# Transposing A^T in three sets as it lands, and GpSimd's level biases behind x1's second split

## The chip, the cores and the metric

The program runs on the 8 cores of one Trainium2 chip. Each core owns 2 of the 16 batches of the output and repeats the work that all of them need; there is no traffic between cores. The metric is the device time of one execution in microseconds, that of the slowest core. Engines are called by the profile's names: PE (matmuls), PEld (its weight loads), DVE (VectorE), ACT (ScalarE), POOL (GpSimd), SP (SyncE, which issues all DMAs here).

## What is computed

Two residual layers with layer norms, in float32. x has shape (16, 512, 128), adj (512, 512). Cut to what matters:

```python
# layer 1: graph convolution with a symmetric normalisation, two batch norms
A = adj + eye(n)
deg = A.sum(axis=0) + A.sum(axis=1) - diagonal(A)
dinv = rsqrt(deg)
A_hat = A * dinv[:, None] * dinv[None, :]
agg = einsum('nm,bmd->bnd', A_hat, x)
h = relu(batchnorm(agg @ W1.T + b1, g1, be1))
x1 = layernorm(x + batchnorm(h @ W2.T + b2, g2, be2))
# layer 2: 8 Euler steps of a linear graph ODE started at x1 @ fc_in_w.T + fc_in_b
f = alph * 0.5 * (adj @ h - h) + h @ w_eff - h + x0
h = h + f / 8
out = layernorm(x1 + h)
```

## The kernel before

Nodes are tiled into T = 4 tiles of 128. A_T holds the four tiles of A transposed, each 128 x 512; x arrives batch by batch in a ring of four tiles. Float32 products of full precision are made of three passes: each operand is split into a high part (rounded for PE) and a low part (the rest), and PE adds high·high, high·low and low·high (`split_mm`, L1005). So each value that PE multiplies needs a copy of its high part (mostly ACT) and a subtraction for the low part (DVE or POOL). Names ending in _hi and _lo are these parts. Every engine runs its own list in the order of the code; semaphores join them. There is no scheduler: the order is written out by hand.

**The opening.** SP loads the small vectors, the four tiles of A_T, two tiles of x, the weights, then the rest. ACT sums each tile of A_T along its rows as it lands (L474: column sums of A). The other sum needs the tiles transposed: DVE adds tiles 0 to 2 into A_sum (L711), PE transposes the last tile into bank 4 and A_sum into bank 2 (L1099), and DVE reduces both (L719). Three small 128x4 adds give the degree (L722 to L724); ACT takes the root, DVE the reciprocal dinv. DVE splits dinv (L729, L731), ACT and DVE make Ah_hi (L479) and Ah_lo (L736) out of A_T and dinv, POOL adds the identity to each tile's diagonal block (L359) before that; for tile 2 it waits for the degree. PE spreads dinv over a row (`spread`, L1028 and L1029, eight matmuls: two ahead of the first aggregation, six behind it), ACT copies the row to dinv_row, and DVE scales the first aggregate with it (L759). `wake_clock` issues matmuls whose result nobody reads.

**The main loop** takes the 16 batches: aggregation (12 matmuls) and the hidden product (6) on PE, splits and statistics on the others, with the powers of the step matrices made in between. Then batch norms, projection, and P2 = P·P.

**The x1 stage** (some 119 to 138 us). PE transposes y; DVE adds x (L878), takes moments (L884, L889), ACT the root, DVE the reciprocal and the scale (L893, L894). DVE normalises x1 (L900), ACT writes x1_hi (L626), and DVE subtracts it for x1_lo in two halves (L907, `x1_low`). This is done for the core's two batches one after the other. PE transposes x1 (L1202) and multiplies P with it (L1208, L1210, L1214), ACT and DVE split both results (L630, L911 and L633, L915). In the same stretch POOL makes the low parts of P2 (`p2_low`, L420), and the four level biases ZB (`level_bias`: four scalings L426 and one add L429 each), in an order by hand that begins behind the projection's pair 6.

**The levels.** Four times PE multiplies by P2 (48 matmuls of 256 columns), DVE adds the bias of the level (L951, `v_sum`, which waits for that level's ZB) and ACT and DVE split the sum. A layer norm over the output ends the kernel; POOL normalises one tile of it.

Of the kernel before, what the change touches and what calls it, by code (L numbers as in the profile page):

```python
# [42 lines left out]
def gnn_core(nc, x, adj_t, adj, vectors, weights, out):  # L43
# [12 lines left out]
    with ExitStack() as ctx:  # L56
# [118 lines left out]
        def cols(k, n):  # L175
            return small[:, k:k + n]
# [7 lines left out]
        rs_parts = cols(90, 2 * T).rearrange("p (part u) -> p part u", part=2)  # L184
# [70 lines left out]
        F_GROUPS = (3, 0, 1, 2, 4, 5)  # L255

# [74 lines left out]
        def _(pool):  # L331
# [15 lines left out]
            for t in range(T):  # L347

                diag = A_T[:, t, t * P:(t + 1) * P]
                pool.wait_ge(colsum_ready, t + 1)  # L350
                if t < 2:
                    pool.wait_ge(A_sum_ready, 1)
                elif t == 2:
                    pool.wait_ge(A_sum_ready, T - 2)

                    pool.wait_ge(deg_ready, 1)
                else:
                    pool.wait_ge(A_tr, 1)
                pool.tensor_tensor(diag, diag, ident[:], ALU.add).then_inc(eye_added, 1)  # L359
# [75 lines left out]
            pool.wait_ge(o_done, 2 * (PAIRS - 2))  # L435
            level_bias(3)
            p2_low(1)
            p2_low(2)
            level_bias(2)
            p2_low(3)  # L440
            for i in (1, 0):
                level_bias(i)
# [229 lines left out]
        def _(dve):  # L672
# [36 lines left out]
            for t in range(1, T - 1):  # L709
                dve.wait_ge(adj_t_in[t], 16)  # L710
                added = dve.tensor_tensor(A_sum[:], A_T[:, 0] if t == 1 else A_sum[:], A_T[:, t],  # L711
                                          ALU.add).then_inc(A_sum_ready, 1)
                if t > 1:
                    added.wait_op(A_sum_ready, t - 1, GE)
                if t == 1:
                    r_powers(1)

            for part, source in enumerate((bank[4], bank[2])):
                n = linked(dve.reduce_sum(rs_parts[:, part], source.rearrange("p (u q) -> p u q", u=T), AX.X).wait_op(  # L719
                    A_tr, part + 1, GE))  # L720
            dve.wait_ge(dve_link, constants_link)
            cs_link = linked(dve.tensor_tensor(cs_dg, cs, dg1, ALU.subtract).wait_op(colsum_ready, T, GE))  # L722
            n = linked(dve.tensor_tensor(rs, rs_parts[:, 0], rs_parts[:, 1], ALU.add).wait_op(dve_link, n, GE))
            dve.tensor_tensor(deg, cs_dg, rs, ALU.add).wait_op(dve_link, n, GE).then_inc(deg_ready, 1)  # L724
# [4 lines left out]
            n = linked(dve.tensor_copy(dinv_hi, dinv).wait_op(dinv_ready, 1, GE))  # L729

            dve.tensor_tensor(dinv_lo, dinv, dinv_hi.bitcast(F32), ALU.subtract).wait_op(  # L731
                dve_link, n, GE).then_inc(dinv_ready, 1)
            dve.tensor_tensor(X_lo[:, 0], x_tile(0), X_hi[:, 0].bitcast(F32), ALU.subtract).wait_op(
                X0_hi_ready, 1, GE).then_inc(X0_split, 1)
            for t in range(T):
                dve.scalar_tensor_tensor(out=Ah_lo[:, t], in0=A_T[:, t], scalar=dinv[:, t:t + 1],  # L736
                                         in1=Ah_hi[:, t].bitcast(F32), op0=ALU.mult, op1=ALU.subtract).wait_op(
                                             Ah_hi_ready, t + 1, GE).then_inc(Ah_ready, 1)
            dve.tensor_tensor(X_lo[:, 1], x_tile(1), X_hi[:, 1].bitcast(F32), ALU.subtract).wait_op(
# [29 lines left out]
            def row_factor():  # L769

                n = linked(dve.tensor_tensor(c_rs, rs, c_n, ALU.mult).wait_op(dve_link, c_link, GE))
# [225 lines left out]
        def _(pe):  # L997
# [111 lines left out]
            pe.wait_ge(adj_t_in[T - 1], 16)  # L1109
            transposed(bank[4], A_T[:, T - 1])  # L1110
            pe.wait_ge(A_sum_ready, T - 2)
            transposed(bank[2], A_sum)
            r_power(2)
            f_mul(0)
            wake_clock(1)
            pe.wait_ge(deg_ready, 1)
            wake_clock(1)
            pe.wait_ge(dinv_ready, 2)
            spread(bank[5], dinv_hi, dinv_lo, range(1))
            aggregate(0)  # L1120
            spread(bank[5], dinv_hi, dinv_lo, range(1, T)).then_inc(dinv_row_mm, 1)
# [227 lines left out]
```

## Time and profile before

| what | value |
|---|---|
| time before, median of 3 runs | 174.79 us (174.35 to 174.99) |
| the profiled execution | 174.74 us |
| its span on the slowest core (5) | 173.2 us |
| spans of the eight cores | 171.1 to 173.2 us |
| PE busy on core 5 | 162.9 us (94%) |
| DVE, ACT, POOL busy | 122.0, 107.6, 76.5 us |
| share of the chain that ended last | PE 81%, DVE 9%, DMA 4%, ACT 3% |

A span runs from a core's first instruction to its last. The time of an execution is the slowest core's span and what lies around it. Busy shares are means over stages with different limits, so what a stage waits for is read from its own timeline. The chain of waits is followed back from the last instruction: at each step to what released it, or to the instruction before it on its engine. In a timeline, a number in brackets is the idle time of the engine before that instruction, and after the arrow stands what ended it. Matmuls overlap, so PE's pace is read from the distance of their starts.

### The profile page before, as it was taken

To read this page: it belongs to the slowest core of one execution; us is meant where nothing else is said; L and a number is where in the kernel's file an instruction comes from. 1 tells how busy PE (TensorE), PEld (TensorE's weight loads), DVE (VectorE), ACT (ScalarE), POOL (GpSimd) and SP (SyncE) were. 2 spreads that over 40 slices of the span, in tenths; PEclk is the share of its full clock that TensorE was granted. 3 is DMA by queue.
4 is the path that set the end of the run, shared out by engine and by line. 5 is a ranking of instruction groups with operands and counts; after the bars stand their busy time and mean duration, and the time that the engine had idled before them with its cause. 6 is when DMAs were issued, how large, how long until landed. Compare 5 with 4: busy or idle time off the path is not lost.

```text
span 173.2 us, 2553 instructions; the slowest of 8 cores (171.1 to 173.2 us)
## 1 busy us (share of the span) xinstructions
PE 162.9 (94%) x827; PEld 133.7 (77%) x827; DVE 122.0 (70%) x267; ACT 107.6 (62%) x235; POOL 76.5 (44%) x87
## 2 busy tenths in 40 slices
PE   4889999999999999999999999999998999999980
PEld 3787788888888888888665656677678899999980
DVE  3469887896796677658966999958997514235583
ACT  6429558959988888766489999906751312012233
POOL 3141339969899998795500000193896000000001
PEclk9999999999999999999999999999999999999998
DMA  5896222222123200000000000000000000000003
GB/s 91 237 344 208 62 64 62 61 61 61 61 64 95 89 0 2 0 4 0 0 0 0 0 0 0 6 0 0 0 0 4 0 0 0 6 0 0 0 4 121
DMA packets 3901, 7.38 MB, mean 43 GB/s; under 512 B 432, under 2 KB 1072, under 8 KB 3760
## 3 DMA queue, kind: packets, MB, share of 16 engines
q1 hardware_dynamic: 3888, 7.22, 14.5%
q8 instruction: 7, 0.11, 0.3%
q14 instruction: 6, 0.05, 0.1%
HBM read 6.69 MB, written 0.52 MB: 42 GB/s over the span
## 4 chain that ended last, share of the span: by engine, by line
PE 81%; DVE 9%; DMA 4%; ACT 3%; SPq 1%; issue 1%; DVEq 0%; ACTq 0%
PE banks L1005 67%; PE banks L1163 6%; DMA A_T<-adj_t 4%; PE banks L1172 2%; DVE x L900 1%; PE banks L1099 1%; PE banks L1069 1%; DVE st_y L982 1%; ACT x_hi L626 1%; DVE x_lo L907 1%; DVE st_x L884 1%; ACT zT L582 1%; SPq L303 1%; ACT rs_y L663 1%; DVE small L809 1%
## 5 line engine op out<-in xcount | busy, mean ns | idle before, releaser
L1005 PE MATMUL banks<-Ah_hi,X_hi 128*128 128x512 f32 x63 | 24.7, 393 | 0.0
L1005 PE MATMUL banks<-Ah_lo,X_hi 128*128 128x512 f32 x63 | 24.6, 390 | 0.0
L1005 PE MATMUL banks<-Ah_hi,X_lo 128*128 128x512 f32 x63 | 24.5, 389 | 0.0
L648 ACT ACTIVATE V_hi<-V 128x256 fp32r<-128x256 f32 x16 | 6.4, 419 | 22.6 <-DVE V L951 22.6
L582 ACT ACTIVATE zT<-zT,small 128x1024 f32<-128x1024 f32 (+1 forms) x20 | 19.9, 1057 | 0.4 <-DVE small L819 0.4
L362 POOL TENSOR_TENSOR X_lo<-X_ring,X_hi 128x512 fp32r<-128x512 f32 x12 | 15.8, 1319 | 9.1 <-ACT X_hi L459 9.1
L763 DVE TENSOR_TENSOR ag_lo<-ag,ag_hi 128x512 fp32r<-128x512 f32 x15 | 15.1, 1007 | 5.8 <-ACT ag_hi L489 4.8
L767 DVE BATCH_NORM_STATS2 st<-zT 128x6 f32<-128x512 f32 x28 | 19.0, 682 | 0.0
L496 ACT ACTIVATE zT<-banks 128x512 f32<-128x512 f32 x32 | 17.4, 593 | 2.5 <-DVE st L782 2.4
L1005 PE MATMUL banks<-V_hi,P_hi 128*128 128x256 f32 x64 | 18.1, 283 | 0.0
L1005 PE MATMUL banks<-V_hi,P_lo 128*128 128x256 f32 x64 | 18.1, 283 | 0.0
L1005 PE MATMUL banks<-V_lo,P_hi 128*128 128x256 f32 x64 | 18.1, 283 | 0.0
L759 DVE TENSOR_TENSOR ag<-banks,dinv_row 128x512 f32<-128x512 f32 x16 | 11.0, 687 | 9.5 <-PE banks L1005 9.5
L489 ACT ACTIVATE ag_hi<-ag 128x512 fp32r<-128x512 f32 x15 | 9.5, 636 | 12.8 <-DVE ag L759 12.8
L446 POOL TENSOR_SCALAR y_out<-y_out,mv_y,rs_y 128x128 f32<-128x128 f32 x1 | 0.8, 786 | 36.9 <-DVE rs_y L984 36.9
L951 DVE TENSOR_TENSOR V<-banks,ZB 128x256 f32<-128x256 f32 x12 | 4.9, 425 | 13.8 <-PE banks L1005 13.8
L1005 PEld LDWEIGHTS banks<-Ah_lo,X_hi 128*128 128x128 f32 x63 | 11.8, 188 | 2.6
L1005 PEld LDWEIGHTS banks<-Ah_hi,X_lo 128*128 128x128 f32 x63 | 11.8, 188 | 2.3
L1005 PEld LDWEIGHTS banks<-Ah_hi,X_hi 128*128 128x128 f32 x63 | 11.8, 188 | 2.2
L415 POOL TENSOR_TENSOR h_lo<-zT,h_hi 128x512 fp32r<-128x512 f32 x1 | 1.3, 1272 | 27.3 <-DVE h_hi L857 27.3
L384 POOL TENSOR_TENSOR G<-G,g_tmp 128x384 f32<-128x384 f32 (+3 forms) x15 | 13.2, 897 | 0.3
L1005 PEld LDWEIGHTS banks<-V_hi,P_hi 128*128 128x128 f32 x64 | 12.3, 192 | 0.0
(217 smaller groups left out, 468.8 us busy)
## 6 DMA issues: line engine op xcount, KB each, us to landing
X_ring<-x SPq DMA_DIRECT2D x14, 256.0 KB, 2.9
A_T<-adj_t SPq DMA_DIRECT2D x4, 256.0 KB, 5.6
A_n<-adj SPq DMA_DIRECT2D x1, 1024.0 KB, 9.4
X_own<-x SPq DMA_DIRECT2D x2, 256.0 KB, 4.1
out<-y_out SPq DMA_DIRECT2D x4, 128.0 KB, 1.8
raw<-weights SPq DMA_DIRECT2D x1, 320.0 KB, 7.8
vec<-vectors SPq DMA_DIRECT2D x1, 73.5 KB, 1.8
```

Source lines behind the costliest of these rows:

```text
L362: pool.tensor_tensor(X_lo[:, b % 2], x_tile(b), X_hi[:, b % 2].bitcast(F32), ALU.subtract).wait_op(X_hi_ready, b, GE).then_inc(X_split, 1)
L384: added = pool.tensor_tensor(G_32[:, slots], G_32[:, slots], g_tmp[:, m % 2, slots], ALU.add)
L489: act.activation(ag_hi[:, b % 2], ag_32[:, b % 2], ACT.Copy).wait_op(ag32_ready, b + 1, GE).then_inc(ag_hi_ready, 1)
L496: act.activation(zT[:, f, b], z_bank(b, f), ACT.Copy).wait_op(z_done, FH * b + f + 1, GE).then_inc(z_stored, 1)
L582: act.activation(z, z, ACT.Relu, bias=t1[:, f:f + 1], scale=s1[:, f:f + 1]).then_inc(h_ready, 1)
L648: act.activation(V_hi[:, i % 2, t], V_32[:, t], ACT.Copy).wait_op(V_sum, T * i + t + 1, GE).then_inc(V_hi_ready, 1)
L759: dve.tensor_tensor(ag_32[:, b % 2], bank[b % 2], dinv_row[:], ALU.mult).wait_op(agg_done, b + 1, GE).then_inc(ag32_ready, 1)
L763: dve.tensor_tensor(ag_lo[:, b % 2], ag_32[:, b % 2], ag_hi[:, b % 2].bitcast(F32), ALU.subtract).wait_op(ag_hi_ready, b + 1, GE).then_inc ...
L767: return dve.bn_stats(st1[:, f, b], zT[:, f, b]).wait_op(z_stored, FH * b + f + 1, GE)
L951: dve.tensor_tensor(V_32[:, t], src.rearrange("p (b d) -> p b d", d=D), bias.unsqueeze(1).broadcast_to([P, OWN, D]), ALU.add).wait_op(V_mm ...
L1005: done = pe.matmul(dst, w, m, start=begin, stop=end, skip_group_check=shared)
L1163: last = pe.matmul(o_bank(j, e), W2_32[:, f], zT[:, f, 2 * j], start=f == 0, stop=f == FH - 1).wait_op(h_ready, relu_count(j, f, 2), GE)
```

## The change

In the opening, A_T is transposed in three sets instead of two: the sum of tiles 0 and 1 (the only sum that DVE still makes), then tile 2, then tile 3, each as soon as it is there, into banks 2, 4 and 1. DVE reduces each set. After two sets it adds up an early row sum and an early degree, and the third set's reduction is then followed by a single add that gives the degree; the whole row sum, which only a later step needs, comes behind it. POOL adds the identity to tiles 2 and 3 as soon as they have been transposed, and no longer waits for the degree. DVE's split of dinv moves behind the four Ah_lo, and all eight matmuls of the spread move behind the first aggregation. One of two wake-up matmuls goes.

In the x1 stage POOL makes the low parts of P2 one after the other, each when its store is there, then waits for the second half of the second batch's x1_lo, and makes the four level biases after that.

```diff
         F_GROUPS = (3, 0, 1, 2, 4, 5)
+        A_TR_BANKS = (2, 4, 1)
# POOL, diagonal blocks
                 if t < 2:
                     pool.wait_ge(A_sum_ready, 1)
-                elif t == 2:
-                    pool.wait_ge(A_sum_ready, T - 2)
-                    pool.wait_ge(deg_ready, 1)
                 else:
-                    pool.wait_ge(A_tr, 1)
+                    pool.wait_ge(A_tr, t)
# POOL, level biases
-            pool.wait_ge(o_done, 2 * (PAIRS - 2))
-            level_bias(3)
-            p2_low(1)
-            p2_low(2)
-            level_bias(2)
-            p2_low(3)
-            for i in (1, 0):
+            for u in range(1, T):
+                p2_low(u)
+            pool.wait_ge(x1_split[1], 2)
+            for i in (3, 2, 1, 0):
                 level_bias(i)
# DVE
-            for t in range(1, T - 1):
-                dve.wait_ge(adj_t_in[t], 16)
-                added = dve.tensor_tensor(A_sum[:], A_T[:, 0] if t == 1 else A_sum[:], A_T[:, t],
-                                          ALU.add).then_inc(A_sum_ready, 1)
...
+            dve.wait_ge(adj_t_in[1], 16)
+            dve.tensor_tensor(A_sum[:], A_T[:, 0], A_T[:, 1], ALU.add).then_inc(A_sum_ready, 1)
+            r_powers(1)
+            def row_sums(part):
+                return linked(dve.reduce_sum(rs_parts[:, part], bank[A_TR_BANKS[part]].rearrange(
+                    "p (u q) -> p u q", u=T), AX.X).wait_op(A_tr, part + 1, GE))
+            row_sums(0)
+            n = row_sums(1)
             dve.wait_ge(dve_link, constants_link)
-            cs_link = linked(dve.tensor_tensor(cs_dg, cs, dg1, ALU.subtract).wait_op(colsum_ready, T, GE))
-            n = linked(dve.tensor_tensor(rs, rs_parts[:, 0], rs_parts[:, 1], ALU.add).wait_op(dve_link, n, GE))
-            dve.tensor_tensor(deg, cs_dg, rs, ALU.add).wait_op(dve_link, n, GE).then_inc(deg_ready, 1)
+            dve.tensor_tensor(cs_dg, cs, dg1, ALU.subtract).wait_op(colsum_ready, T, GE)
+            n = linked(dve.tensor_tensor(rs_early, rs_parts[:, 0], rs_parts[:, 1], ALU.add).wait_op(dve_link, n, GE))
+            dve.tensor_tensor(deg_early, cs_dg, rs_early, ALU.add).wait_op(dve_link, n, GE)
+            n = row_sums(2)
+            dve.tensor_tensor(deg, deg_early, rs_parts[:, 2], ALU.add).wait_op(dve_link, n, GE).then_inc(deg_ready, 1)
+            rs_link = linked(dve.tensor_tensor(rs, rs_early, rs_parts[:, 2], ALU.add))
...
# PE
-            pe.wait_ge(adj_t_in[T - 1], 16)
-            transposed(bank[4], A_T[:, T - 1])
-            pe.wait_ge(A_sum_ready, T - 2)
-            transposed(bank[2], A_sum)
+            pe.wait_ge(A_sum_ready, 1)
+            transposed(bank[A_TR_BANKS[0]], A_sum)
+            for t in range(2, T):
+                pe.wait_ge(adj_t_in[t], 16)
+                transposed(bank[A_TR_BANKS[t - 1]], A_T[:, t])
             r_power(2)
             f_mul(0)
-            wake_clock(1)
             pe.wait_ge(deg_ready, 1)
             wake_clock(1)
+            aggregate(0)
             pe.wait_ge(dinv_ready, 2)
-            spread(bank[5], dinv_hi, dinv_lo, range(1))
-            aggregate(0)
-            spread(bank[5], dinv_hi, dinv_lo, range(1, T)).then_inc(dinv_row_mm, 1)
+            spread(bank[5], dinv_hi, dinv_lo, range(T)).then_inc(dinv_row_mm, 1)
```

DVE's list around the degree, before (node_hi and node_lo hold the split of dinv, small holds the sums and the degree):

```order
L711 TENSOR_TENSOR A_sum<-A_sum,A_T 128x512
L719 TENSOR_REDUCE small<-banks 128x4 x2
L722 TENSOR_TENSOR small<-small 128x4
L723 TENSOR_TENSOR small<-small 128x4
L724 TENSOR_TENSOR small<-small 128x4
L727 CAST X_hi<-X_ring 128x512
L728 RECIPROCAL small<-small 128x4
L729 CAST node_hi<-small 128x4
L731 TENSOR_TENSOR node_lo<-small,node_hi 128x4
L733 TENSOR_TENSOR X_lo<-X_ring,X_hi 128x512
L736 SCALAR_TENSOR_TENSOR Ah_lo<-A_T,small,Ah_hi 128x512 x4
```

And in the changed kernel, from behind the first two reductions on; L722 is the degree:

```order
L718 TENSOR_TENSOR small<-small 128x4
L719 TENSOR_TENSOR small<-small 128x4
L720 TENSOR_TENSOR small<-small 128x4
L712 TENSOR_REDUCE small<-banks 128x4
L722 TENSOR_TENSOR small<-small 128x4
L723 TENSOR_TENSOR small<-small 128x4
L726 CAST X_hi<-X_ring 128x512
L727 RECIPROCAL small<-small 128x4
L728 TENSOR_TENSOR X_lo<-X_ring,X_hi 128x512
L731 SCALAR_TENSOR_TENSOR Ah_lo<-A_T,small,Ah_hi 128x512 x4
L734 CAST node_hi<-small 128x4
L736 TENSOR_TENSOR node_lo<-small,node_hi 128x4
```

One large add is gone, a third reduction and two small adds have come, and the split of dinv stands behind the four Ah_lo.

POOL's list from the low part of P2's first tile on, before (P_lo are the low parts of P2, ZB the level biases):

```order
L415 TENSOR_TENSOR h_lo_77<-zT,h_hi_74 128x512
L420 TENSOR_TENSOR P_lo<-P_32_84,P_hi 128x512
L426 TENSOR_SCALAR ZB<-g_row,small 128x128 x4
L429 TENSOR_TENSOR ZB<-ZB,g_row 128x512
L420 TENSOR_TENSOR P_lo<-P_32_84,P_hi 128x512 x2
L426 TENSOR_SCALAR ZB<-g_row,small 128x128 x4
L429 TENSOR_TENSOR ZB<-ZB,g_row 128x512
L420 TENSOR_TENSOR P_lo<-P_32_84,P_hi 128x512
```

And in the changed kernel:

```order
L413 TENSOR_SCALAR W_32_88<-raw 128x256
L414 TENSOR_TENSOR h_lo_77<-zT,h_hi_74 128x512
L419 TENSOR_TENSOR P_lo<-P_32_84,P_hi 128x512 x4
L425 TENSOR_SCALAR ZB<-g_row,small 128x128 x4
L428 TENSOR_TENSOR ZB<-ZB,g_row 128x512
```

The four low parts now stand together, and all four level biases (the last two rows, four times) behind them and behind the new wait.

## Rows read from the trace of the kernel before

**Rows 1.** cores view: span and mean granted clock of two cores

```profile
core 2: 172.7 us, clock 0.999
...
core 5: 173.2 us, clock 0.997
```

**Rows 2.** chain of waits, core 5: start us, length us, engine, what, line

```profile
18.25 65.15 PE banks L1005 x288
...
124.00 1.33 DVE x_lo L907
...
128.07 2.26 DVE x L900 x4
...
138.42 26.65 PE banks L1005 x222
```

**Rows 3.** timeline, PE, the opening: start us, length us, instruction [idle before it]

```profile
9.47 1.09 PE L1099 MATMUL banks<-ident,A_T 128*128 128x128 f32 x4 [1.33 <-DMA A_T<-adj_t]
10.35 1.06 PE L1099 MATMUL banks<-ident,A_sum 128*128 128x128 f32 x4
...
14.23 0.73 PE L1047 MATMUL banks<-Ah_hi,X_hi 128*128 128x512 f32 x1
...
21.56 0.50 PE L1005 MATMUL banks<-ag_lo,W_hi 128*128 128x512 f32 x1
```

**Rows 4.** timeline, DVE, the opening

```profile
7.50 0.69 DVE L711 TENSOR_TENSOR A_sum<-A_T 128x512 f32<-128x512 f32 x1 [1.42 <-DMA A_T<-adj_t]
...
11.45 0.69 DVE L719 TENSOR_REDUCE small<-banks 128x4 f32<-128x512 f32 x1 [0.16 <-PE banks L1099]
...
12.37 0.16 DVE L724 TENSOR_TENSOR small<-small 128x4 f32<-128x4 f32 x1
...
13.25 0.37 DVE L731 TENSOR_TENSOR node_lo<-small,node_hi 128x4 fp32r<-128x4 f32 x1
...
20.81 0.69 DVE L763 TENSOR_TENSOR ag_lo<-ag,ag_hi 128x512 fp32r<-128x512 f32 x1 [0.70 <-ACT ag_hi L489]
```

**Rows 5.** timeline, POOL, the opening

```profile
12.68 0.93 POOL L359 TENSOR_TENSOR A_T<-A_T,ident 128x128 f32<-128x128 f32 x2 [2.20 <-DVE small L724]
```

**Rows 6.** timeline, DVE of core 0, the opening

```profile
10.61 0.69 DVE L719 TENSOR_REDUCE small<-banks 128x4 f32<-128x512 f32 x1 [0.19 <-PE banks L1099]
```

**Rows 7.** timeline, PE, the x1 stage

```profile
125.38 1.26 PE L1214 MATMUL banks<-PT_hi,x_lo 128*128 128x512 f32 x4
...
127.09 0.33 PE L1005 MATMUL banks<-G_hi,x1T_lo 128*128 128x128 f32 x1 [0.28 <-DVE x1T_lo L911]
...
129.61 0.28 PE L1005 MATMUL banks<-G_hi,x1T_lo 128*128 128x256 f32 x1
130.47 0.63 PE L1202 MATMUL banks<-ident,x 128*128 128x128 f32 x4 [0.57 <-DVE x L900]
```

**Rows 8.** source view of two lines: duration ns min/median/max, first and last start us

```profile
L907 DVE TENSOR_TENSOR x_lo<-x,x_hi x4: 404/490/1327, 124.0 to 132.9; 128x256 fp32r<-128x256 f32 x4
...
L900 DVE TENSOR_SCALAR x<-xy,mv_x,rs_x x8: 334/432/1317, 122.2 to 129.9; 128x128 f32<-128x128 f32 x8
```

**Rows 9.** timeline, POOL, the x1 stage

```profile
123.75 1.29 POOL L429 TENSOR_TENSOR ZB<-ZB,g_row 128x512 f32<-128x512 f32 x1
...
128.49 1.40 POOL L429 TENSOR_TENSOR ZB<-ZB,g_row 128x512 f32<-128x512 f32 x1
```

**Rows 10.** timeline, ACT, the x1 stage

```profile
124.56 0.60 ACT L630 ACTIVATE x1T_hi<-banks 128x512 fp32r<-128x512 f32 x1
```

**Rows 11.** timeline, DVE, the first sums that read a level bias

```profile
144.21 0.79 DVE L951 TENSOR_TENSOR V<-banks,ZB 128x256 f32<-128x256 f32 x2 [4.43 <-PE banks L1005]
```

**Rows 12.** core 6, windows: stretch, busy us of five engines, PEclk, DMA share, GB/s

```profile
14.00:16.00 2.00, 2.00 (x6) 1.52 (x6) 2.00 (x4) 2.00 (x7) 0.00 (x0) 0.50 0.79 266
```

**Rows 13.** core 6, timeline, PE's weight loads in the first aggregation

```profile
14.12 0.33 PEld L1005 LDWEIGHTS banks<-Ah_hi,X_lo 128*128 128x128 f32 x1
...
17.11 0.26 PEld L1005 LDWEIGHTS banks<-Ah_lo,X_hi 128*128 128x128 f32 x1
```

More of the change, by code:

```diff
@@ L183, in gnn_core @@
         d_cl, eps, act_warm = (cols(86 + i, 1) for i in range(3))
-        rs_parts = cols(90, 2 * T).rearrange("p (part u) -> p part u", part=2)
+        rs_parts = cols(90, 3 * T).rearrange("p (part u) -> p part u", part=3)
+        rs_early, deg_early = cols(108, T), cols(112, T)
         wide = [ctx.enter_context(nc.psum_tensor(f"banks{2 * i}", [P, 2, 512], F32)) for i in range(4)]
@@ L708, in _ @@
             dve.wait_ge(adj_t_in[0], 16)
-            for t in range(1, T - 1):
-                dve.wait_ge(adj_t_in[t], 16)
-                added = dve.tensor_tensor(A_sum[:], A_T[:, 0] if t == 1 else A_sum[:], A_T[:, t],
-                                          ALU.add).then_inc(A_sum_ready, 1)
[L713 to L720, printed above, removed]
-            dve.wait_ge(dve_link, constants_link)
-            cs_link = linked(dve.tensor_tensor(cs_dg, cs, dg1, ALU.subtract).wait_op(colsum_ready, T, GE))
-            n = linked(dve.tensor_tensor(rs, rs_parts[:, 0], rs_parts[:, 1], ALU.add).wait_op(dve_link, n, GE))
-            dve.tensor_tensor(deg, cs_dg, rs, ALU.add).wait_op(dve_link, n, GE).then_inc(deg_ready, 1)
+            dve.wait_ge(adj_t_in[1], 16)
[6 more added lines that the diff above has]
+            n = row_sums(1)
+            dve.wait_ge(dve_link, constants_link)
+            dve.tensor_tensor(cs_dg, cs, dg1, ALU.subtract).wait_op(colsum_ready, T, GE)
[4 more added lines that the diff above has]
+            rs_link = linked(dve.tensor_tensor(rs, rs_early, rs_parts[:, 2], ALU.add))
             dve.wait_ge(*x_arrived(0))
@@ L728, in _ @@
             dve.reciprocal(dinv, sd).wait_op(sd_ready, 1, GE).then_inc(dinv_ready, 1)
-            n = linked(dve.tensor_copy(dinv_hi, dinv).wait_op(dinv_ready, 1, GE))
-            dve.tensor_tensor(dinv_lo, dinv, dinv_hi.bitcast(F32), ALU.subtract).wait_op(
-                dve_link, n, GE).then_inc(dinv_ready, 1)
             dve.tensor_tensor(X_lo[:, 0], x_tile(0), X_hi[:, 0].bitcast(F32), ALU.subtract).wait_op(
@@ L738, in _ @@
                                              Ah_hi_ready, t + 1, GE).then_inc(Ah_ready, 1)
+            n = linked(dve.tensor_copy(dinv_hi, dinv).wait_op(dinv_ready, 1, GE))
+            dve.tensor_tensor(dinv_lo, dinv, dinv_hi.bitcast(F32), ALU.subtract).wait_op(
+                dve_link, n, GE).then_inc(dinv_ready, 1)
             dve.tensor_tensor(X_lo[:, 1], x_tile(1), X_hi[:, 1].bitcast(F32), ALU.subtract).wait_op(
@@ L769, in row_factor @@
             def row_factor():
-                n = linked(dve.tensor_tensor(c_rs, rs, c_n, ALU.mult).wait_op(dve_link, c_link, GE))
+                n = linked(dve.tensor_tensor(c_rs, rs, c_n, ALU.mult).wait_op(dve_link, rs_link, GE))
                 dve.tensor_tensor(c1, c_rs, c_d, ALU.add).wait_op(dve_link, n, GE).then_inc(c1_ready, 1)
```

## The prediction

> **What bounds the kernel now.** I read the cores' spans first: core 5 is the slowest with 173.2 us, core 2 has 172.7 [rows 1], and the profiled execution took 174.74 us, so 1.54 us lie around the slowest span; the median of the runs, 174.79, is 0.05 above this execution, and the sum below is made against 174.74. Then the chain of waits: after the opening, one piece of 288 matmuls runs on PE from 18.25 to 83.4, 0.226 us each, and from 138.42 another of 222, 0.12 us each, to 165.07 [rows 2]. In such pieces a faster helper gains nothing. What can move is in front of them: the opening up to the first aggregation, and the x1 stage, where the chain leaves PE for DVE twice (L907 for 1.33 us, L900 for 2.26 us) [rows 2]. The change touches these two places, so each is costed from its own timeline.
>
> **x1 stage: GpSimd's level biases move behind x1's second split.** Line L907 has four equal instructions, the shortest of 0.404 us and the longest of 1.327; L900 has eight, 0.334 to 1.317 [rows 8]. The long L907 runs 124.00 to 125.33 and ends just after POOL's bias add (123.75 to 125.04); the second block of L900 runs 128.07 to 130.33 and holds the one of 1.317, beside POOL's bias add of 128.49 to 129.89 [rows 2, 9]. So in these rows a DVE instruction with operands in SBUF stands still while POOL is inside an instruction of its own. After the change POOL has only the four low parts of P2 there, which wait for the same ScalarE stores as before; the sixteen bias scalings and four bias adds begin after DVE's last x1 split, some 132 us.
>
> What PE waits for there: the four matmuls of x1's low half start at 125.38; four at 0.226 and two of the top level at 0.12 bring the third top-level matmul to 126.52, but it starts at 127.09, behind x1T_lo: 0.57 us. The last matmul before the second transpose starts at 129.61, so the transpose could start at 129.73; it starts at 130.47, behind L900: 0.74 us [rows 7]. Together 1.31 us.
>
> Do both go? The first L907 gives back up to 1.327 - 0.404 = 0.92 us, which brings the second split and the statistics forward by as much; x1T_lo then hangs on ScalarE's x1T_hi, 124.56 to 125.16 [rows 10], and ends about 125.9 (0.1 for the hand-over, 0.67 for its own time as an estimate from the equally large subtraction L763, 0.69 [rows 4]), before PE asks at 126.5. The second L900 block ended at 130.33; 0.9 earlier at its start and with four at the median of 0.43 [rows 8] it ends at 127.2 + 1.7 = 128.9; PE, relieved of 0.57, asks at 129.16. So both waits go, with 0.26 us to spare; if L900 gained nothing in length (2.26), it would end at 129.4 and 0.25 us of the second wait would stay. Bounds: 1.0 and 1.5 (the upper for PE's own hand-overs between these pieces); I take 1.35.
>
> The new wait on POOL (x1's second split, some 132 us) has the four level biases behind it, and behind those only one tile of the output at the very end. Who waits for them is DVE's first sum with a level bias, at 144.21 and ready by PE only then [rows 11], 1.7 us earlier with what is gained in front. Adding one level takes 1.29 to 1.40 [rows 9], its four scalings about as long (an estimate from the equal size), so the first is there at 135 and the last at 143.5: 7.5 us of cover for the first, and each later level is read at least 48 matmuls of 0.12, 5.8 us, after the one before. What POOL now runs beside is DVE's V splits between 132 and 136, needed by PE after 140: each may stand for one POOL instruction, cost nothing. P2's low parts come no later. If the cover were gone, one level's 2.8 us would stand in the chain.
>
> **Opening: three transposed sets and degree sums in parts.** Before, PE transposes the last tile at 9.47 and the sum of the other three at 10.35, 0.88 us apart, the second set lasting 1.06 [rows 3]; DVE reduces the second set from 11.45, and the degree add starts 0.92 later, at 12.37 [rows 4]. Removed: one 128x512 add on DVE. Added: four transposes, a third reduction (0.69), two 128x4 adds (0.16 each).
> After, on core 5: the first sum is ready at 7.50 + 0.69 = 8.19; a hand-over from DVE to PE costs 0.14 (L900 ends 130.33, PE starts 130.47 [rows 2, 7]), so the sets start at 8.33, 9.21, 10.09 and the third ends about 11.15. The reductions run 9.45 and 10.3 to 11.0; the early adds (0.39 for three, as before from 12.14 to 12.53) end 11.4; the third reduction runs 11.35 to 12.04, and one add starts at 12.08 instead of 12.37: **0.29 us earlier**. With narrow spacing on PE the third set hangs on the last tile's landing (PE starts on it at 9.47 [rows 3]) and the gain is at most about 1.0. The other end is core 0: its last reduction starts at 10.61 already [rows 6], while three sets at 0.88 put it at 11.2 on any core with wide spacing, and DVE's three reductions, a loss of about 0.35 there (core 2 runs alike). So -0.35 to +1.0 by core; it is nearest to +0.3 on the slowest core.
>
> GpSimd's last two diagonal adds stood behind the degree, 12.68 to 13.61, and the dinv split beside them took 0.37 [rows 4, 5] where 128x4 adds take 0.16: 0.2 us are freed, one added row-sum add takes 0.1 back. The dinv split moves behind four Ah_lo, its two instructions are the same time on the same queue. PE's last wait of the opening is at 21.56, right behind ag_lo's end at 21.50 [rows 3, 4], so what counts is DVE's queue up to there: +0.1. All eight spread matmuls now follow the first aggregation instead of six; two more at 0.12 are covered by that wait, and cost 0.24 if it were gone. The aggregation itself starts earlier (14.23 before [rows 3]) since no spread stands ahead of it. ScalarE's and SP's queues keep their order; SP's load of the fifth x tile is released a little earlier.
>
> The diagonal adds now run at 10 to 11.5, beside the small degree adds. The rows above say that a DVE add can stand for such an instruction (0.47). The Trainium skill (SBUF — State Buffer, "Who interferes with whom") says that VectorE and GpSimd share one pair of ports and that whichever comes second is blocked fully; the x1 rows agree (1.33 against 0.40). That rule speaks for the second part of the change and against the first: it would make rival B.
>
> **Sum.** Core 5: 173.2 - 1.35 - 0.29 - 0.1 = 171.5. Core 2: 172.7 - 1.35 + 0.35 - 0.1 = 171.6, and it becomes the slowest. 171.6 + 1.54 = 173.1 us.
>
> **Rivals.**
> A, the forecast: 173.1 us, chance 0.68.
> B: the opening loses. Third set, third reduction, and two diagonal adds (0.93 [rows 5]) in front of the small adds make the degree of a core like 2 later by 0.35 + 0.9: 172.7 - 1.35 + 1.25 - 0.1 = 172.5, time 174.0. For it: the adds now fall in the same microsecond. Against: between two POOL adds DVE can slip in, and the reductions read PSUM. Chance 0.17.
> C: in the x1 stage x1T_lo stays late, since ScalarE's x1T_hi (ends 125.16) or the statistics set it, not L907. Its 0.57 stays, 0.78 goes: 173.7. Against: 0.6 us between its computed end and PE's demand. Chance 0.09.
> D, slower: PE's clock. On core 6 the granted clock in 14 to 16 us is 0.50 [rows 12], that is 1.2 GHz, and the loads of the first aggregation stand 0.43 apart (seven steps in 2.99) until 17.11 [rows 13]. If a late core does this over the whole aggregation, which starts at about 13.6, and the eight spreads behind it (at 0.24), the second aggregation starts at 13.6 + 5.2 + 1.9 = 20.7 instead of shortly before 18.25: 2.4 us later, less 1.35: 175.8. It decides from where the narrow spacing returns only after 18.6 (18.25 + 1.35, less eight narrow spreads). For it: a wake-up matmul is removed. Against: PE has 12 transposes between 8.3 and 11.2, where it stood idle until 9.47. Chance 0.06.
>
> **How the numbers follow.** About 0.5% (173.9 to 175.7) is what a measurement of this kernel can tell from no change. Faster holds A and C nearly whole and a third of B: 0.82. Same: most of B: 0.13. Slower: D, 0.05. The range reaches from 172.4 (opening +1.0 on every core that matters) to 174.2, behind B; D lies outside.
>
> **What would show it.** Right: no L907 or L900 above 0.5 us, PE's second x1 transpose without idle time in front and 1.3 us earlier against the first; level biases between 132 and 144; the degree add 0.3 earlier on a late core and later on cores like 0. B shows as 128x4 adds of 0.3 or more beside L358's diagonal adds. C shows as idle PE behind x1T_lo. D shows as weight loads of 0.33 past 17 us. The forecast is wrong if DVE's x1 instructions stay long with POOL idle.

## The result and the profile after

The changed kernel takes 173.17 us (median of 6 runs, 172.82 to 173.85) where the kernel before, timed beside it, takes 174.88 (174.35 to 175.22): a ratio of 0.9907, 95% interval 0.9885 to 0.993. The forecast was 173.1. The profiled execution took 172.82 us; its slowest core is now core 4, with 171.3 us, the fastest core 6 (cores view: span, mean granted clock). A few executions, one each of E1, E2 and E4 among them, took some 193 us with cores of one die at a granted clock down to 0.81; the medians in this document hold them, the ratios and intervals don't.

```profile
core 4: 171.3 us, clock 0.986
...
core 6: 170.1 us, clock 0.994
```

**x1 stage.** The source view of the two lines that stalled in [rows 8] (now L906 and L899; duration ns min/median/max, first and last start us; core 4):

```profile
L906 DVE TENSOR_TENSOR x_lo<-x,x_hi x4: 404/412/417, 123.1 to 130.7; 128x256 fp32r<-128x256 f32 x4
...
L899 DVE TENSOR_SCALAR x<-xy,mv_x,rs_x x8: 332/335/338, 121.8 to 127.2; 128x128 f32<-128x128 f32 x8
```

No instruction of the two lines is longer than 0.42 us; the longest were 1.327 and 1.317. PE's timeline of this stage, core 4 (start us, length us, instruction):

```profile
123.45 0.60 PE L1200 MATMUL banks<-ident,x 128*128 128x128 f32 x4
...
124.82 1.08 PE L1212 MATMUL banks<-PT_hi,x_lo 128*128 128x512 f32 x4
...
125.90 0.27 PE L1004 MATMUL banks<-G_hi,x1T_lo 128*128 128x128 f32 x1
...
128.39 0.28 PE L1004 MATMUL banks<-G_hi,x1T_lo 128*128 128x256 f32 x1
128.51 0.60 PE L1200 MATMUL banks<-ident,x 128*128 128x128 f32 x4
```

Neither of the two waits of [rows 7] is left. The two transposes of x1 start 5.06 us apart. On core 5 of the kernel before it was 6.56, on its other cores 6.4 to 6.8; after the change all eight show 5.05 to 5.07. So this stretch is 1.5 us shorter on core 5, and 1.4 to 1.7 on the eight.

A further 0.2 us goes ahead of it. The add of level bias 3 stood at 115.78 to 117.07, beside the small sums of the projection's batch norm, and one of these ends with it. Before, POOL and DVE of core 5:

```profile
115.78 1.29 POOL L429 TENSOR_TENSOR ZB<-ZB,g_row 128x512 f32<-128x512 f32 x1
116.73 0.34 DVE L865 TENSOR_TENSOR small<-small,vec 128x1 f32<-128x1 f32 x1
```

And DVE of core 4 after the change:

```profile
116.45 0.16 DVE L864 TENSOR_TENSOR small<-small,vec 128x1 f32<-128x1 f32 x1
```

From the start of the batch norm's aggregation (BATCH_NORM_AGGREGATE) to PE's first transpose of y it took 2.68 to 2.78 us on the eight cores before, and takes 2.56 or 2.57 after.

POOL's timeline in the x1 stage, core 4:

```profile
125.25 1.28 POOL L419 TENSOR_TENSOR P_lo<-P,P_hi 128x512 fp32r<-128x512 f32 x1 [3.44 <-ACT P L536]
131.30 1.41 POOL L425 TENSOR_SCALAR ZB<-g_row,small 128x128 f32<-128x128 f32 x4 [4.78 <-DVE x_lo L906]
132.80 1.34 POOL L428 TENSOR_TENSOR ZB<-ZB,g_row 128x512 f32<-128x512 f32 x1
...
141.79 1.29 POOL L428 TENSOR_TENSOR ZB<-ZB,g_row 128x512 f32<-128x512 f32 x1
```

The biases begin when the last x1_lo is there and end at 143.08. DVE's timeline shows what they now stand beside, and their first reader:

```profile
133.24 1.18 DVE L955 TENSOR_TENSOR V_lo<-V,V_hi 128x256 fp32r<-128x256 f32 x1
...
142.21 0.78 DVE L950 TENSOR_TENSOR V<-banks,ZB 128x256 f32<-128x256 f32 x2 [4.43 <-PE banks L1004]
```

One V split stood for a bias add (1.18 us against 0.41 for its like) and nobody waited for it. The first sum with a bias waits for PE as it did in [rows 11], not for POOL.

**Opening.** DVE, core 4:

```profile
8.74 1.29 DVE L712 TENSOR_REDUCE small<-banks 128x4 f32<-128x512 f32 x2 [0.41 <-PE banks L1098]
9.95 0.18 DVE L718 TENSOR_TENSOR small<-small 128x4 f32<-128x4 f32 x1
10.06 0.48 DVE L719 TENSOR_TENSOR small<-small 128x4 f32<-128x4 f32 x1
10.58 0.16 DVE L720 TENSOR_TENSOR small<-small 128x4 f32<-128x4 f32 x1
10.66 0.68 DVE L712 TENSOR_REDUCE small<-banks 128x4 f32<-128x512 f32 x1
11.37 0.16 DVE L722 TENSOR_TENSOR small<-small 128x4 f32<-128x4 f32 x1
```

One of the early adds takes 0.48 us instead of 0.16. It runs beside POOL's four diagonal adds (8.82 to 10.52). PE, core 4 (in brackets the idle time before, and what ended it):

```profile
10.12 0.33 PE L1004 MATMUL banks<-R_hi,b_lo 128*128 128x384 f32 x1
11.69 0.47 PE L1034 MATMUL banks<-wake,ones 128*128 128x512 f32 x1 [1.23 <-DVE small L722]
12.90 0.79 PE L1046 MATMUL banks<-Ah_hi,X_hi 128*128 128x512 f32 x1 [0.74 <-ACT Ah_hi L476]
13.49 0.63 PE L1048 MATMUL banks<-Ah_hi,X_lo 128*128 128x512 f32 x1
13.91 0.63 PE L1050 MATMUL banks<-Ah_lo,X_hi 128*128 128x512 f32 x1
...
16.43 0.40 PE L1004 MATMUL banks<-Ah_lo,X_hi 128*128 128x512 f32 x1
...
21.45 0.39 PE L1004 MATMUL banks<-ag_lo,W_hi 128*128 128x512 f32 x1
```

PE is done with the opening's products at 10.45, waits 1.23 us for the degree, runs one wake-up matmul and waits 0.74 again. The first aggregation then starts 0.43 us apart and returns to 0.23 only at 16.4. The windows of core 4 show the granted clock (stretch, then busy us of PE, PEld, DVE, ACT and POOL, then PEclk):

```profile
10.00:12.00 2.00, 0.77 (x4) 0.33 (x2) 1.93 (x10) 0.21 (x1) 0.52 (x2) 1.00 1.04 329
12.00:14.00 2.00, 1.26 (x4) 0.81 (x4) 1.79 (x4) 1.87 (x4) 0.00 (x0) 0.74 1.07 343
14.00:16.00 2.00, 2.00 (x6) 1.56 (x5) 1.97 (x6) 2.00 (x7) 0.00 (x0) 0.50 0.80 273
16.00:18.00 2.00, 2.00 (x13) 1.72 (x11) 2.00 (x5) 0.98 (x5) 0.76 (x1) 0.91 0.31 99
```

Cores 0, 1 and 4 fall to 0.50, that is 1.2 GHz, in the first aggregation; before, only core 6 did there [rows 12, 13]. But the clock fell before too, on cores 3, 4 and 7, at 9.4 to 9.9 us, under the transposes and the products with R. This is core 3 of the kernel before:

```profile
10.00:12.00 2.00, 2.00 (x10) 2.00 (x10) 1.77 (x6) 0.04 (x1) 0.00 (x0) 0.50 0.78 254
```

There it cost little: from the first reduction to the reciprocal it is 1.95 to 2.24 us on fallen and other cores alike, and from there to ag_lo 8.0 on all but core 6 (9.03). So in these executions the change moved the fall to where it costs more. After the change the reciprocal to DVE's ag_lo takes 7.95 us on cores that don't fall and 8.45 to 8.95 on those that do. The slowest core's first ag_lo matmul starts at 21.45 where it started at 21.56 [rows 3]: the opening gave 0.1 us in these two executions, and the later biases' 1.5 and 0.2 are as large as the whole gain of 1.71.

### The profile page after: what moved, and what is told of

Its sections match the earlier page's. It is cut to its first block, busy times and chain, and to the rows that moved or that the text cites. A ratio compares the mean times of both kernels' runs of the same rounds, so it can differ in the third digit from the quotient of the medians.

```text
span 171.3 us, 2560 instructions; the slowest of 8 cores (170.1 to 171.3 us)
## 1 busy us (share of the span) xinstructions
PE 160.4 (94%) x830; PEld 132.4 (77%) x830; DVE 120.3 (70%) x269; ACT 107.5 (63%) x235; POOL 76.3 (45%) x87
## 4 chain that ended last, share of the span: by engine, by line
PE 83%; DVE 8%; DMA 3%; ACT 3%; issue 1%; SPq 0%; DVEq 0%; ACTq 0%
PE banks L1004 68%; PE banks L1161 6%; DMA A_T<-adj_t 3%; PE banks L1170 2%; PE banks L1206 1%; PE banks L1208 1%; PE banks L1212 1%; DVE small L712 1%; PE banks L1068 1%; DVE st_y L981 1%; ACT zT L579 1%; ACT rs_y L660 1%; DVE small L808 1%; DVE mv_y L987 1%; PE banks L1200 1%
## 5 line engine op out<-in xcount | busy, mean ns | idle before, releaser
L1004 PE MATMUL banks<-Ah_hi,X_hi 128*128 128x512 f32 x63 | 25.2, 400 | 0.0
L1004 PEld LDWEIGHTS banks<-V_hi,P_lo 128*128 128x128 f32 x64 | 12.3, 192 | 0.0
```

Source lines behind the costliest of these rows:

```text
L1004: done = pe.matmul(dst, w, m, start=begin, stop=end, skip_group_check=shared)
```

## The experiments

The runs of E1 to E4, of E5 to E8, of E9 and E10, and of E11 and E12 shared a chip and the runs of the kernel before, so kernels of different groups are compared by their ratios. "Fallen" counts the cores of the profiled execution, of eight, whose first-aggregation matmuls run at a granted clock of 0.50. A fall that is over within the aggregation's first matmul isn't counted: three cores of the kernel before, three of E1 and one of E10 show one, from 9 or 10 us on.

| kernel | us | ratio to before (95%) | x1's transposes apart, us | fallen |
|---|---|---|---|---|
| the change | 173.17 | 0.9907 (0.9885 to 0.993) | 5.06 | 3 |
| E1, x1's part alone | 173.46 | 0.9903 (0.9877 to 0.9929) | 5.06 | 0 |
| E2, the opening alone | 175.0 | 1.0 (0.9985 to 1.0015) | 6.2 to 6.8 | 5 |
| E3, biases without the wait | 173.01 | 0.989 (0.987 to 0.9911) | 5.06 | 5 |
| E4, diagonals behind the degree | 173.1 | 0.9886 (0.9863 to 0.9909) | 5.06 | 4 |
| E5, one wake-up put back | 173.27 | 0.9883 (0.9865 to 0.9901) | 5.06 | 2 |
| E6, two wake-ups on each side | 173.11 | 0.9876 (0.9848 to 0.9904) | 5.06 | 0 |
| E7, two biases early again | 174.12 | 0.9936 (0.9917 to 0.9954) | 5.5 to 5.8 | 1 |
| E8, two memsets in their place | 174.17 | 0.9937 (0.9913 to 0.9961) | 5.1 | 5 |
| E9, E4 and E6 together | 172.43 | 0.987 (0.9844 to 0.9895) | 5.06 | 0 |
| E10, E4 and wake-ups 3 and 1 | 172.4 | 0.9861 (0.9837 to 0.9884) | 5.06 | 0 |
| E11, E9's opening, x1 as before | 174.58 | 0.9961 (0.9946 to 0.9977) | 6.5 to 6.8 | 0 |
| E12, the change again | 173.59 | 0.9925 (0.9898 to 0.9952) | 5.06 | 6 |

### E1 and E2: one half of the change each

E1 is the kernel before with POOL's new order in the x1 stage; E2 is the changed kernel with the old one. The same lines go in and out:

```diff
-            pool.wait_ge(o_done, 2 * (PAIRS - 2))
-            level_bias(3)
-            p2_low(1)
-            p2_low(2)
-            level_bias(2)
-            p2_low(3)
-            for i in (1, 0):
+            for u in range(1, T):
+                p2_low(u)
+            pool.wait_ge(x1_split[1], 2)
+            for i in (3, 2, 1, 0):
                 level_bias(i)
```

> The kernel before with only GpSimd's list in the x1 stage changed. Theory: the x1 stage alone is worth the 1.5 us that the distance of the two x1 transposes on PE lost (6.56 us before, 5.06 after), so about 173.4 us and that distance 5.0 to 5.1. Rival: the opening carries half of the gain, then 174.0 or more. If the second x1 normalisation were long for a reason of its own, the distance would stay above 5.8.

> The changed kernel with GpSimd's list of the x1 stage as before: the opening alone. Theory: 174.5 us, 0.2 to 0.5 below the kernel before, the distance of the x1 transposes 6.5 us. Rival B (the opening loses to the third set and the diagonal adds): 175.0 or more. Rival: the opening gives more than 1 us, 173.8 or less.

E1 has the whole gain of the change, 0.9903, and E2 has none, 1.0 with 0.26 us to either side (0.0015 of 174.9). So the opening's part, as it was made, is worth nothing that can be measured; the 0.2 to 0.5 us expected of E2 did not come, and its time is the one named for rival B. E2's trace shows what stood against a gain: its degrees come no later than before (the reciprocal starts 2.4 to 3.3 us after the last column sum, before 2.7 to 3.4), but five cores fall and pay for it behind the reciprocal (8.94 us to ag_lo against 7.96). That these falls are the cause is tested in E6 and E9 to E11.

### E3: the level biases without the wait

```diff
-            pool.wait_ge(x1_split[1], 2)
             for i in (3, 2, 1, 0):
                 level_bias(i)
```

> The changed kernel without the wait for x1's second split: the level biases follow P2's last low part at once, some 126.5 us, beside the second batch's normalisation and split. Theory (DVE stands still while GpSimd is in an instruction): the second block of x1 normalisations takes over 1.5 us instead of 1.1, PE waits again before its second x1 transpose, distance 5.4 to 6.0, time 0.3 to 0.8 above the changed kernel. Rival: only the first batch's split ever mattered, then the time equals the changed kernel's within 0.2.

The loss that I expected is not there. POOL and DVE, core 4 of E3:

```profile
126.02 1.50 POOL L425 TENSOR_SCALAR ZB<-g_row,small 128x128 f32<-128x128 f32 x4
127.61 1.28 POOL L428 TENSOR_TENSOR ZB<-ZB,g_row 128x512 f32<-128x512 f32 x1
```

```profile
125.98 1.27 DVE L898 TENSOR_SCALAR x<-xy,mv_x,rs_x 128x128 f32<-128x128 f32 x4
```

The four short scalings lengthen the second normalisation from 1.11 to 1.27 us only, and the long bias add starts after it has ended (127.25). What gives the gain is that the biases stand behind all low parts of P2. The wait itself adds nothing that these intervals show; that the long add misses the normalisation is a matter of 0.36 us.

### E4, E5 and E6: the opening's two suspected costs, one at a time

E4 lets the last two diagonal adds of POOL wait for the degree again:

```diff
                 else:
                     pool.wait_ge(A_tr, t)
+                    if t == 2:
+                        pool.wait_ge(deg_ready, 1)
```

> The changed kernel with the diagonal adds of tiles 2 and 3 back behind the degree. Theory: the second early add is back at 0.16 us (0.48 in the changed kernel) and the degree some 0.3 us earlier against the first reduction, but the two adds (0.9 us) now run beside DVE's split of the first x tile, which stands for up to 0.6 us: time within 0.3 of the changed kernel. Rival B's price holds (the adds beside the degree are a pure loss): 0.3 to 0.5 below the changed kernel.

E5 puts the removed wake-up matmuls back ahead of PE's wait for the degree, and E6 puts two on each side (each `wake_clock(1)` issues one product):

```diff
             f_mul(0)
+            wake_clock(1)        # E5;  E6: wake_clock(2)
             pe.wait_ge(deg_ready, 1)
             wake_clock(1)        # E5;  E6: wake_clock(2)
```

> The changed kernel with the wake-up matmul that the change took away put back between the F product and the wait for the degree. Theory (rival D's clock eats the opening's gain: three of the changed kernel's eight cores run the first aggregation at 1.2 GHz after PE stood idle): fewer such cores, at most two, and 0.1 to 0.4 us below the changed kernel's 173.17. Rival (the idle time does not decide): three to six such cores as before, same time within 0.1.

> The changed kernel with two wake-up matmuls ahead of the wait for the degree and two behind it (none and one in the changed kernel). Theory: at most one core runs the first aggregation at 1.2 GHz; the cores that did lose 0.5 us there (low part of the first hidden product at 21.4 instead of 20.9), so the time falls to some 172.7. Rival: the extra matmuls themselves delay the first aggregation on a core with wide spacing (0.43 each), time 173.2 to 173.6.

E4 mends the adds: from the first reduction to the reciprocal it takes 2.87 us on cores 0 and 3, against 3.12 and 3.13 on cores 4 and 0 of the changed kernel, where one small add takes 0.48. The stall costs 0.25 us. But four cores still fall, and the time is that of the change within both intervals. E6 mends the clock: no core falls, and ag_lo follows the reciprocal by 7.96 us on all eight. In its profiled execution the last tile landed late on some cores (up to 10.44 us, 9.75 at most in the changed kernel), so its ag_lo matmul on the slowest core, at 21.69, shows no gain. On its core 3, where the transposes were late, the extra matmuls held the first aggregation up (it starts 1.67 us after the reciprocal instead of 1.04), as the rival said, but ag_lo came no later for it. E5 has two fallen cores, which says little: in the kernels with the change's opening unaltered (the change, E2, E3, E7, E8, E12) one to six fall. The intervals of E4, E5 and E6 all overlap the change's, so none of the three settles it.

### E7 and E8: what a GpSimd instruction costs in the x1 stage

E7 is the changed kernel with biases 3 and 2 back in their old places:

```diff
-            for u in range(1, T):
-                p2_low(u)
+            pool.wait_ge(o_done, 2 * (PAIRS - 2))
+            level_bias(3)
+            p2_low(1)
+            p2_low(2)
+            level_bias(2)
+            p2_low(3)
             pool.wait_ge(x1_split[1], 2)
-            for i in (3, 2, 1, 0):
+            for i in (1, 0):
                 level_bias(i)
```

E8 leaves all biases behind the split and has two memsets of ZB (128x1024) ahead of the last low part of P2:

```diff
-            for u in range(1, T):
-                p2_low(u)
+            p2_low(1)
+            p2_low(2)
+            pool.memset(ZB[:, 0:2], 0.0).then_inc(zb_set, 1)
+            pool.memset(ZB[:, 2:4], 0.0).then_inc(zb_set, 1)
+            p2_low(3)
             pool.wait_ge(x1_split[1], 2)
+            pool.wait_ge(zb_set, 2)
             for i in (3, 2, 1, 0):
                 level_bias(i)
```

> The changed kernel with the level biases 3 and 2 in their old places and only 1 and 0 behind x1's second split. Theory: the one bias that runs beside the first batch's split makes all of the first wait and delays the second normalisation, which then runs at 1.1 us: the distance of the x1 transposes is 5.8 us (6.56 before, 5.06 in the changed kernel), time about 0.7 above the changed kernel. Rival: all of the 1.5 us hangs on this one bias: 6.4 to 6.6 us, time 1.4 above it.

> The changed kernel with two writes of zeros by GpSimd (128x1024 each, about 1 us) where level bias 2 stood, beside the first batch's normalisation and split; the biases are made later as in the changed kernel. It measures whether a GpSimd instruction that only writes SBUF holds DVE up. Theory (DVE stands for any GpSimd instruction): the first x1 low part takes 0.8 us or more instead of 0.41, the distance of the x1 transposes is over 5.3 us. Rival (only GpSimd instructions that read SBUF): 0.41 us and 5.06, time as the changed kernel.

DVE, then POOL, of core 4 of E7:

```profile
122.51 1.27 DVE L903 TENSOR_SCALAR x<-xy,mv_x,rs_x 128x128 f32<-128x128 f32 x4
...
124.57 1.31 DVE L910 TENSOR_TENSOR x_lo<-x,x_hi 128x256 fp32r<-128x256 f32 x1
```

```profile
124.14 1.46 POOL L428 TENSOR_TENSOR ZB<-ZB,g_row 128x512 f32<-128x512 f32 x1
```

One bias add is enough to bring one long x1_lo back (1.31 us, ending 0.28 behind the add), and with it PE's 0.28 us of idle time ahead of its first x1T_lo matmul. The transposes stand 0.5 to 0.75 us further apart than in the change. So one bias, level 2, holds 0.5 to 0.75 of this stretch's 1.5 us; by difference, not by a run of its own, the rest, 0.75 to 1.0, belongs to the two that came behind it. Level 3 holds the 0.2 us ahead of the stretch: with it back, the stretch from the batch norm's aggregation to the transposes of y takes 2.68 to 2.82 us again. The time is 0.5 us above the change by the ratios, where 0.7 was expected.

DVE, then POOL, then PE, of core 7 of E8:

```profile
122.63 2.49 DVE L904 TENSOR_SCALAR x<-xy,mv_x,rs_x 128x128 f32<-128x128 f32 x4
```

```profile
122.63 0.95 POOL L437 MEMSET ZB<- 128x1024 f32 x1
123.52 0.95 POOL L438 MEMSET ZB<- 128x1024 f32 x1
```

```profile
125.26 0.63 PE L1205 MATMUL banks<-ident,x 128*128 128x128 f32 x4 [0.75 <-DVE x L904]
```

An instruction that only writes SBUF holds DVE's normalisation up as well: 2.49 us instead of 1.10, and the first transpose of x1 waits for it, so the loss stands ahead of the first transpose and the distance to the second stays at 5.1. The two signs expected, an x1_lo of 0.8 us and a distance over 5.3, did not come: no memset fell beside x1_lo, and whether a write alone delays that two-input subtraction isn't shown.

### E9 and E10: both costs mended

E9 is the change with the edits of E4 and E6. E10 has three wake-up matmuls ahead of the wait and one behind it.

> The change with both suspected opening costs removed at once: the third block's diagonal waits for the degrees, as in the kernel before, and two wake-up matmuls stand on each side of PE's wait for the degrees. Theory (a falling PE clock and the two stalled degree additions are what ate the opening's gain, one as large as the other): the reciprocal starts about 2.4 us after the last column sum's start (2.99 in the changed kernel), no core falls, ag_lo starts 7.97 us after the reciprocal on every core, so 0.5 to 0.6 us earlier than in the kernel before; total 172.4 to 172.9, ratio about 0.987. Rival (the opening's end is set by the tiles' landing and by the slowest of eight cores, whatever the order of the degree work): ag_lo's first matmul on the slowest core stays at 21.4 or later and the time is that of the changed kernel, 173.2, ratio 0.990.

> As the run with two wake-up matmuls on each side, but three ahead of PE's wait for the degrees and one behind it. Theory (what matters is that PE does not idle before the first aggregation): no core falls, the reciprocal to ag_lo distance is 7.97 us everywhere, and the time is within 0.2 us of the two-and-two kernel, 172.4 to 172.9. Rival (PE's work behind the wait matters, or three matmuls ahead of it hold the aggregation up): at 0.47 us each, three end about 1.4 us after the f product; where the degrees come earlier than that, the first aggregation matmul starts up to 0.5 us later, and the time is 173.2 or more.

172.43 and 172.4 us, ratios 0.987 and 0.9861: the lowest of all runs here. E10's interval ends just below the change's (0.9884 against 0.9885), E9's overlaps it by 0.001, and both overlap those of E3 to E6. DVE of core 4 in E9:

```profile
8.11 1.28 DVE L714 TENSOR_REDUCE small<-banks 128x4 f32<-128x512 f32 x2
9.33 0.26 DVE L720 TENSOR_TENSOR small<-small 128x4 f32<-128x4 f32 x1
9.51 0.15 DVE L721 TENSOR_TENSOR small<-small 128x4 f32<-128x4 f32 x1
9.69 0.16 DVE L722 TENSOR_TENSOR small<-small 128x4 f32<-128x4 f32 x1
9.77 0.68 DVE L714 TENSOR_REDUCE small<-banks 128x4 f32<-128x512 f32 x1
10.49 0.16 DVE L724 TENSOR_TENSOR small<-small 128x4 f32<-128x4 f32 x1
```

The windows of the same core:

```profile
10.00:12.00 2.00, 1.30 (x5) 0.46 (x3) 1.90 (x7) 0.97 (x3) 1.21 (x2) 1.00 1.05 334
12.00:14.00 2.00, 1.89 (x7) 1.23 (x8) 2.00 (x3) 2.00 (x4) 0.24 (x1) 1.00 1.07 355
14.00:16.00 2.00, 2.00 (x14) 1.66 (x13) 1.97 (x7) 2.00 (x8) 0.00 (x0) 1.00 0.82 286
```

From the first reduction to the degree 2.38 us instead of 2.63, the clock never below 1.00, and the first aggregation takes 3.27 us up to the first spread matmul (12.02 to 15.29) where it took 4.46 (12.90 to 17.36). The latest first ag_lo matmul of the eight cores starts at 20.86 in both runs (21.45 in the change): 0.6 us, and the total is 0.7 us lower. In both runs this latest core is one of those with late transposes (sets 0.87 us apart), whose small adds take 0.16 with E4's edit or without it, so the traces point to the wake-up matmuls for what the total gained; no run of these two tells the edits apart. E10's rival, that three wake-ups hold the aggregation up, didn't come true. On its core 0 PE idles 0.75 us behind the last wake-up, as it did in the change.

### E11 and E12: is it the opening, or the chip?

E11 is E9's opening with the x1 stage as before; E12 is the changed kernel unaltered, on the same chip.

> The opening's part of the change alone (GpSimd's biases and low parts of P2 as in the kernel before), with its two costs mended: the third block's diagonal behind the degrees, two wake-up matmuls on each side of PE's wait for them. Theory (the unmended opening was worth nothing only because of the stalled degree additions and the clock falls): no core falls, the reciprocal starts 2.4 to 2.6 us after the last column sum's start on most cores, ag_lo 8.0 us later; time 0.5 to 0.7 us under the kernel before, 174.1 to 174.4, ratio about 0.9965. Rival (the two mends only pay together with the later biases, or the 0.7 us between the mended kernels and the changed one is the difference of two chips or calls): ratio 1.0 as for the unmended opening.

> The changed kernel itself, unaltered, beside the mended opening on the same chip. Theory: 1.5 to 1.7 us under the kernel before (173.1 to 173.4), ratio 0.990 to 0.991, with two to five cores whose first-aggregation matmuls fall to a granted clock of 0.50, so that the mended kernels at ratio 0.986 to 0.987 stay 0.6 us or more below it. Rival (the mended kernels' lead was that of the chip and the call): ratio 0.987 here too, and no fallen cores.

E11 is at 0.9961 (0.9946 to 0.9977), clear of 1.0 and of E2's interval: the mended opening alone is worth 0.0039 of 175 us, 0.7 us, where the unmended one was worth nothing. Its reciprocal did not keep to the 2.4 to 2.6 us after the last column sum that were expected on most cores (2.32 to 3.52). The two halves multiply to 0.9903 times 0.9961 = 0.9865, which is what E9 and E10 show. E12 is at 0.9925 with six fallen cores; its interval lies above those of E10 (up to 0.9884) and, barely, E9 (up to 0.9895); six fallen cores are one more than expected. The mends were run together here, and how the 0.7 us divides between them stays open. So does how much of it the three sets have: no run adds wake-up matmuls to the opening of the kernel before.

## Why the prediction was right, and where it was wrong

**What bounds the kernel: right.** The long matmul pieces kept their lengths. The first was 65.15 us in [rows 2] and is 64.76 now, the second was 26.65 and is 26.65 again in the chain of the changed kernel (start us, length us), and ahead of it x_lo's 1.33 and the second normalisation's 2.26 us are gone:

```profile
124.98 0.92 PE banks L1212 x4
125.89 2.78 PE banks L1004 x24
128.67 0.44 PE banks L1200 x4
...
136.42 26.65 PE banks L1004 x222
```

**x1 stage: the mechanism right, the term too small.** It was priced at 1.35 us. E1, which is this part alone, gained 0.0097 of 174.9 us, 1.7 (1.2 to 2.2). Of this 1.5 lie between the transposes on core 5, the sum's upper bound, and 1.4 to 1.7 on the eight cores. The sum took the two waits (1.31); the rest is PE's time at x1's low half itself: from the first transpose to the first of its four matmuls 1.36 us (core 4) instead of 1.47 (core 5 before), and from there to the next piece 0.91 instead of 1.10. The other 0.2 stood in no term: the prediction went from the longest rows of two lines, and level bias 3, some 8 us earlier, is in none of them. E7 shows that the biases of levels 2 and 3 hold their shares; that of the other two is a difference. That the biases cost nothing at 131 to 143 us, and that V's splits stand beside them for free, came as written. That the new wait is what keeps POOL out of the way was not claimed in the sum; E3 gains as much without it. Rival C is out: x1T_lo no longer ends a wait.

**Opening: the step that failed.** The prediction put the degree 0.29 us earlier on core 5, DVE's queue 0.1 earlier, a loss of 0.35 on cores 0 and 2, and core 2 as the slowest. Core 4 is the slowest, and the opening's whole gain is zero within 0.26 us (E2). Two of its terms were wrong.

First, the two early adds were priced at 0.16 each. Beside the diagonal adds one or two take 0.31 to 0.5 us on five cores of eight, in the changed kernel and in E2. That is rival B's mechanism, with the sign that the prediction names for it; it had been given 0.9 us in its price and cost 0.25 (E4). The Trainium skill (SBUF — State Buffer, "Who interferes with whom") says that a VectorE instruction with two SBUF inputs contends with a GpSimd instruction that reads SBUF, and that a reduction never does on this chip. The rows agree with both: of the six in the opening's fence only a two-input add is long, and the reductions, which here read banks, keep their 0.68.

Second, and larger: PE's clock. The removed wake-up matmul stood in no term of the sum, only in rival D, and D was set aside with "PE has 12 transposes between 8.3 and 11.2, where it stood idle until 9.47". The runs show the reverse. Where the transposes run narrow (sets some 0.46 us apart, on core 4), PE is done at 10.45 and idles, with one wake-up in some 2.4 us, until the first aggregation; there the clock falls, and up to 1.0 us is lost between reciprocal and ag_lo. In the profiled execution of the change cores 2, 5 and 7 have wide transposes (0.87), are busy up to the degree, and don't fall. In the kernel before, PE of core 5 was busy for the whole of 10 to 14 us. So the cores that fell are cores that were early on PE, though not all early cores fell. That the idle time is what counts is shown by E6 and E9 to E11: with two or three more matmuls in it no core falls in the aggregation. D's own price, 2.4 us later and 175.8 in all, was too high, since the clock came back at 16.4 on core 4 and not behind 18.6. D did not decide the sign, but its mechanism took the opening's gain.

**The total** came out at 173.17 against 173.1 because two errors offset, which is luck: x1 gave some 0.35 us more than its term, and the opening, which by the sum was to take 0.25 off the slowest span (173.2 - 1.35 - 171.6), gave 0.1 in the profiled execution and nothing in E2.

**What stays open.** How the opening's 0.7 us after the mends divides between the wake-up matmuls, the diagonal adds and the three sets. Why core 6 of the changed kernel idled as long as cores 0, 1 and 4 (1.01 us before the wake-up, 0.75 behind it) and kept its clock, and why E12 has six fallen cores where the first profile of the same kernel has three. The 0.60 us that DVE's L893 takes in the x1 stage (a like one takes 0.28) stands beside P2's low part, which the change didn't move.

## What to carry to other kernels

Move GpSimd work by what VectorE does at that moment: here a GpSimd instruction of 1.3 us beside a short VectorE one on the critical path cost up to 1 us of it, and the same instruction some microseconds later cost nothing. Look for this wherever the two run side by side, not only at the two longest rows: a VectorE instruction of 0.16 us lost 0.2 as well. When work ahead of a matmul stage gets shorter, look at what TensorE does in the time won. If it idles there, its clock can take the gain back, and a few matmuls that nobody reads may be worth more than the saving. Test the halves of a change alone: here one half held the whole gain, and the other half was worth nothing as made, and 0.7 us with two small mends, one of which, the wake-up matmuls, the old opening might have used too.

## What the runs showed of the hardware that was not expected

- A fall of the clock to 0.50 in the first aggregation cost up to 1.0 us between reciprocal and ag_lo (8.95 against 7.95), and it came behind idle time of PE. With one wake-up matmul, behind PE's wait for the degree (the change, E2, E3, E4, E7, E8, E12), 29 of 56 profiled cores fell there, all of them cores whose PE stood idle ahead of that matmul; with two or three ahead of the wait for the degree (E6, E9, E10, E11) none of 32. A fall ahead of the aggregation cost far less: core 1 of E10 stood at 0.50 between 10 and 12 us, and its ag_lo still followed the reciprocal by 8.0.
- The granted clock of the opening's first microseconds is not to be read from the windows alone. Core 2 of E9 shows 1.00 between 8 and 10 us, while its first two sets of transposes start 0.87 us apart (7.93 and 8.80); on core 4 of the same run they start 0.46 apart (7.43 and 7.89).
- A GpSimd memset, which reads nothing, delayed VectorE's one-input normalisation to 2.49 us from 1.10 (E8). The Trainium skill (SBUF — State Buffer, "Who interferes with whom") counts `tensor_scalar` among the operations that can take the pair of ports shared with GpSimd; this trace agrees. Short GpSimd instructions cost far less: four scalings of 128x128 lengthened the same normalisation to 1.27 only (E3).
